# Two-layer decoder on one Trainium2 chip: the last experts' token weights spread over the partitions by DMAs, with new instruction tables

## The edit

In the last layer the weights reach all partitions by DMA. The turned weights of a group (`le_rwT`, now two buffers) are stored to a scratch of 20 x 256 float32 in device memory (`spread_weights`). Then five DMAs per group load four experts' rows each, 4 KB, into all 128 partitions (512 KB written per DMA), into a ring of five buffers. The buffers are space lent by finished stages: `ml_vB`, `sa_km` and `sa_pT`. `le.scale` reads the buffer instead of a PSUM bank. The pieces `le.spread`, `le.sel`, `r1.parts`, `r1.pturn` and `r1.pcopy` are gone. All DMAs are issued by SyncE in one order: the store, a wait for it, the loads, and the results of group j - 2 behind the second load of group j.

```diff
-    sel = g.sb("le_sel16", [3 * E, E, P], bf16)
-    rwT = g.sb("le_rwT", [E, TOK])
+    rwT = g.sb("le_rwT", [E, 2, TOK])
+    (vB, vB_free), (km, km_free), (pT, pT_free) = (g.lent[k] for k in ("ml_vB", "sa_km", "sa_pT"))
+    SIZE = C * TOK
+    wide = [(of[:, at:at + SIZE].rearrange("p (c n) -> p c n", c=C), free)
+            for of, at, free in ((vB, 0, vB_free), (vB, SIZE, vB_free), (km, 0, km_free), (km, SIZE, km_free), (pT, 0, pT_free))]
...
+        for n in range(CPG * N):
+            j, k = n // CPG, n % CPG
+            if k == 0:
+                sp.wait_ge(rwT_done, j + 1)
+                sp.dma_start(g.weights[j, :, :], rwT[:, j % 2, :]).then_inc(kept, 16)
+                sp.wait_ge(kept, 16 * (j + 1))
+            if n < RING:
+                sp.wait_ge(*wide[n][1])
+            else:
+                sp.wait_ge(xw_done, 2 * (n - RING) + 2)
+            sp.dma_start(wide[n % RING][0], g.weights[j:j + 1, C * k:C * k + C, :].to_broadcast([P, C, TOK])).then_inc(spread[n % RING], 16)
+            if k == 1 and j >= 2:
+                store(j - 2)
...
-            for e in range(2):
-                mm = pe.matmul(bank.ap[:, TOK * e:TOK * e + TOK], sel[:, 2 * pair + e, :], router.parts[:, j % 2, :], start=True, stop=True)
-            mm.then_inc(b_ready, 1)
-            bank.left = (xw_done, n + 1)
...
+    def scale(engine, n):
+        j, pair = n // PAIRS, n % PAIRS
+        k = n // 2
+        engine.wait_ge(spread[k % RING], 16 * (k // RING + 1))
...
+        if n >= XB:
+            m = n - XB
+            engine.wait_ge(down_done, m + m // PAIRS + 1)
+        engine.tensor_tensor(xw[:, n % XB, :, :], wide[k % RING][0][:, 2 * (n % 2):2 * (n % 2) + 2, :],
+                             router.xT[:, j, :].unsqueeze(1).to_broadcast([D, 2, TOK]), ALU.mult).then_inc(xw_done, 1)
```

The other half of the change is in the tables: all four are written anew, for every stage. The last words of TensorE's table, before and after:

```diff
-        le.spread.32@3 le.down.28 le.down.29 le.bias.2 le.down.30@3 le.down.31 le.down.32 le.spread.33@6 le.spread.34@0
-        le.spread.35@1 le.spread.36@2 le.down.33 le.down.34 le.spread.37@1 le.spread.38@4 le.spread.39@2 le.down.35 le.down.36
-        le.down.37 le.down.38 le.down.39 le.bias.3
+        le.down.24 le.down.25 le.down.26 le.down.27 le.down.28 le.down.29 le.bias.2 le.down.30@0 le.down.31 le.down.32 le.down.33
+        le.down.34 le.down.35 le.down.36 le.down.37 le.down.38 le.down.39 le.bias.3
```

More of the change, by code:

```diff
@@ L52 @@
-        xa.aturn.2@2 r1.pturn.0@3 xa.pturn.12@1 r1.logits.1@0 xa.pturn.13@3 le.spread.0@6 xa.values.12@5 xa.values.13
-        le.rturn.0@2 xa.pturn.14@1 xa.final.2@4 le.spread.1@3 le.spread.2@0 le.down.0@1 xa.values.14 xa.pturn.15@6 le.spread.3@4
-        le.spread.4@2 le.down.1 xa.values.15 le.spread.5@7 le.spread.6@3 le.down.2 le.spread.7@0 xa.aturn.3@6 le.down.3 le.down.4
-        r1.turn.2@2 r1.pturn.1@7 xa.final.3@4 le.spread.8@3 le.down.5 le.spread.9@7 le.down.6 le.down.7 r1.hidden.2@5 le.down.8
@@ new lines @@
+        ml.scores.2@0 sa.bias.0@5~1 ml.values.1@4 xa.vproject.1@7 r0.turn.0@0~1 r0.logits.0@7~3 se.up.0@6 ml.fturn.2@5 se.up.1@0
+        ml.qturn.3@3 ml.values.2@5 se.up.2@2 r0.pturn.0@6 ml.gates.3@4 se.spread.0@7 se.spread.1@5 se.spread.2@1 se.up.3@6
+        se.down.0@0 se.down.1 se.down.2 r0.turn.1@2 se.down.3 se.up.4@2 r0.logits.1@5 se.up.5@6 se.up.6@0 r0.turn.2@2~1
+        sa.turn.0@3 se.up.7@4 ml.scores.3@0 sa.vproject.0@7~1 xa.kproj.0@5 r0.pturn.1@6 xa.kproj.1@4 se.spread.4@7 se.spread.5@1
@@ new lines @@
+        ml.values.3@2 se.spread.6@0 ml.fturn.3@3 sa.partner.0@6 r0.logits.2@5 se.up.8@0 se.up.9@2 se.down.4@5 se.down.5 se.down.6
+        r0.pturn.2@0 se.down.7 se.spread.8@7 se.up.10@0 se.spread.9@4 se.spread.10@5 se.up.11@2 sa.project.0@4 r0.turn.3@1
+        se.down.8@0 r0.logits.3@7 se.down.9 se.down.10 se.down.11 se.up.12@2 se.up.13@6 se.up.14@0 se.up.15@4 sa.scores.0@0
+        r0.pturn.3@7 sa.turn.1@6 se.spread.12@5~1 se.spread.13@7 sa.project.1@6 sa.partner.1@4 sa.turn.2@3 sa.scores.1@0
@@ new lines @@
+        xa.pturn.11@2 xa.values.10 xa.values.11 xa.scores.6@0 r1.turn.1@7 le.rturn.0@4~3 xa.aturn.2@7 xa.final.2@5~2
+        xa.scores.7@0 r1.hidden.1@5 r1.logits.1@7~1 xa.pturn.12@6~6 xa.pturn.13@3 xa.pturn.14@7 xa.values.12@1 xa.values.13
+        xa.pturn.15@0~2 xa.values.14 le.rturn.1@0 r1.turn.2@4 xa.values.15 le.down.0@5 r1.hidden.2@2 le.down.1 r1.logits.2@2
+        xa.aturn.3@1 le.down.2 le.down.3 xa.final.3@0 le.down.4 le.down.5 le.down.6 le.down.7 le.down.8 le.down.9 le.bias.0
+        le.rturn.2@3 le.down.10@4 le.down.11 le.down.12 le.down.13 r1.turn.3@7 le.down.14 r1.hidden.3@7 le.down.15 le.down.16
@@ L84 @@
+        xa.acopy.3 r1.exp.2 le.rcopy.2 r1.xcopy.3 r1.gelu.3 r1.exp.3 le.rcopy.3
     """,
     "dve": """
[L86 to L89 removed]
@@ L90 @@
-        r0.norm.0 ml.heads.1 xa.bias.0 ml.product.2 r0.best.0 se.hid.0 r0.weights.0 ml.finish.1 se.hid.1 se.hid.2 r0.stats.1
-        se.hid.3 se.weigh.0 se.weigh.1 se.weigh.2 ml.heads.2 r0.norm.1 se.add.0 ml.finish.2 r0.stats.2 sa.stats.0 r0.norm.2
-        ml.product.3 se.hid.4 sa.norm.0 r0.best.1 r0.weights.1 se.hid.5 se.hid.6 r0.best.2 r0.weights.2 se.hid.7 ml.heads.3
-        se.weigh.4 se.weigh.5 se.weigh.6 se.hid.8 ml.finish.3 sa.rope2.0 r0.stats.3 se.weigh.8 r0.norm.3 se.add.1 sa.rope.0
@@ new lines @@
+        la.norm.3 la.rope.2 la.weigh.0 la.kvm.1 ml.casts.0 la.add.0 ml.stats.0 la.weigh.1 la.kvm.2 ml.norm.0 la.rope.3 la.weigh.2
+        la.add.1 ml.stats.1 la.kvm.3 ml.scan.0 la.add.2 ml.stats.2 xa.casts.0 ml.norm.1 sa.casts.0 ml.norm.2 la.weigh.3
+        ml.product.0 ml.scan.1 ml.scan.2 ml.heads.0 ml.product.1 ml.finish.0 r0.stats.0 la.add.3 xa.bias.0 ml.stats.3 sa.bias.0
+        r0.norm.0 ml.product.2 ml.heads.1 r0.best.0 ml.norm.3 ml.finish.1 r0.weights.0 se.hid.0 se.hid.1 ml.heads.2 se.weigh.0
@@ L988, in dve @@
             if j >= 2:
-                dve.wait_ge(part_step, 4 * (j - 1))
+                if not hidden:
+                    dve.wait_ge(part_step, 4 * (j - 1))
                 for ready in s.rw_reads(j - 2):
```

194 lines of the change are left out of this document (85 added, 109 removed).

## The computation

```python
x = x + _L0_attn_ref(_layernorm(x), ...)       # "la": linear attention, 16 heads of 8
x = x + _L0_xattn_ref(_layernorm(x), ctx, ...) # "ml": mLSTM cell over the context, 8 heads
x = x + _L0_ffn_ref(_layernorm(x), ...)        # "r0", "se": router, top 2 of 8 gated experts
x = x + _L1_attn_ref(_layernorm(x), ...)       # "sa": causal softmax attention
x = x + _L1_xattn_ref(_layernorm(x), ctx, ...) # "xa": softmax attention over the context
x = x + _L1_ffn_ref(_layernorm(x), ...)        # "r1", "le": router, top 2 of 20 linear experts
```

```python
h = jax.nn.gelu(xf @ wg1 + bg1, approximate=False)
logits = (h @ wg2 + bg2)[:, :E]                # E = 20 experts
probs = jax.nn.softmax(logits, axis=-1)
top_vals, top_idx = jax.lax.top_k(probs, K)    # K = 2
gates = zeros((N, E)).at[arange(N)[:, None], top_idx].set(top_vals)
y = sum over e of gates[:, e, None] * (xf @ We[e] + be[e])   # a lax.scan
```

## Baseline

| what | us |
|---|---|
| median of 3 runs | 285.49 (285.04 to 285.74) |
| the profiled execution, its time | 282.88 |
| its span, first to last instruction, slowest core | 280.8 |
| spans of the 8 cores | 278.1 to 280.8 |
| TensorE busy | 253.2 (90%) |
| VectorE busy | 194.8 (69%) |
| ScalarE busy | 131.8 (47%) |
| GpSimd busy | 78.2 (28%) |

### Profiler output for the unedited kernel

One profiled execution on the slowest core, in us unless ns is written; L12 is line 12 of the kernel. 1 busy time (PEld: TensorE's weight loads), 2 busy tenths in 40 slices (PEclk: granted clock), 3 DMA queues, 4 the chain that ended last, 5 costly groups with the idle time before them and its releaser, 6 DMA issues.

```text
span 280.8 us, 6596 instructions; the slowest of 8 cores (278.1 to 280.8 us)
## 1 busy us (share of the span) xinstructions
PE 253.2 (90%) x2545; PEld 192.1 (68%) x2545; DVE 194.8 (69%) x540; ACT 131.8 (47%) x244; POOL 78.2 (28%) x172
## 2 busy tenths in 40 slices
PE   0599979888999799999999999998799999899996
PEld 0266647566688568868777677676377778688785
DVE  0678895996857868668888698985943556865551
ACT  1053674428417853637767777789470012520100
POOL 6446753431132333082564022131100210110000
PEclk9999995999689999999999999999965599999999
DMA  5999000000000000000000000000000000000000
GB/s 137 244 280 313 14 4 4 0 4 0 2 0 0 2 2 1 0 2 0 2 1 2 2 4 4 2 2 2 1 2 0 4 0 0 21 0 21 0 19 21
DMA packets 6047, 7.86 MB, mean 28 GB/s; under 512 B 256, under 2 KB 5504, under 8 KB 5760
## 3 DMA queue, kind: packets, MB, share of 16 engines
q1 hardware_dynamic: 4832, 6.24, 8.0%
q10 hardware_dynamic: 1184, 1.19, 1.8%
HBM read 6.90 MB, written 0.52 MB: 26 GB/s over the span
## 4 chain that ended last, share of the span: by engine, by line
PE 66%; DVE 14%; ACT 7%; issue 7%; DMA 3%; POOL 2%; DVEq 0%; POOLq 0%; ACTq 0%
PE psum L1541 15%; PE psum L1042 7%; PE psum L1068 6%; PE psum L1374 5%; PE psum L1390 4%; PE psum L1530 4%; ACT L182 3%; PE psum L421 3%; DMA x<-in_x 3%; PE psum L1361 3%; PE psum L440 1%; PE psum L1054 1%; PE psum L1408 1%; PE psum L1315 1%; DVE ml_q_tok L312 1%
## 5 line engine op out<-in xcount | busy, mean ns | idle before, releaser
L1541 PE MATMUL psum<-pack_last,se_hid 128*128 128x128 f32 x320 | 45.5, 298 | 0.1
L1541 PEld LDWEIGHTS psum<-pack_last,se_hid 128*128 128x128 f32 x320 | 41.3, 207 | 4.7 <-issue 3.3
L1564 DVE TENSOR_TENSOR se_hid<-psum,ml_dE 128x512 f32<-128x512 f32 x40 | 26.1, 686 | 21.6 <-PE psum L1530 18.0
L182 ACT ACT_TABLE_LOAD x21 | 26.9, 1283 | 18.3 <-PE psum L892 4.6
L1042 PE MATMUL psum<-r_xT,pack_se 128*128 128x256 f32 x128 | 29.6, 383 | 1.9 <-ACT ml_kE L1195 0.8
L1042 PEld LDWEIGHTS psum<-r_xT,pack_se 128*128 128x128 f32 x128 | 23.7, 190 | 5.6 <-issue 1.8
L171 PE MATMUL psum<-idle_zeros 128*128 128x512 bf16 x29 | 10.8, 433 | 9.3 <-DMA pack_la<-in_la 8.1
L1068 PE MATMUL psum<-pack_se,se_hid 128*128 128x128 f32 x128 | 18.2, 301 | 0.0
L1068 PEld LDWEIGHTS psum<-pack_se,se_hid 128*128 128x128 f32 x128 | 17.2, 213 | 1.0 <-issue 0.8
L292 POOL TENSOR_SCALAR r_stats_var<-r_stats_mv 128x2 f32<-128x2 f32 x8 | 1.8, 220 | 53.8 <-DVE r_stats_mv L286 53.8
L951 POOL CAST r_parts<-r_rw 128x16 bf16<-128x16 f32 (+1 forms) x8 | 1.7, 208 | 47.0 <-DVE r_rw L995 47.0
(11 more groups left out here) (241 smaller groups left out, 552.7 us busy)
## 6 DMA issues: line engine op xcount, KB each, us to landing
pack_se<-in_se SPq DMA_DIRECT2D x1, 1540.0 KB, 14.9
...
pack_la<-in_la ACTq DMA_DIRECT2D x1, 648.0 KB, 7.2
x<-in_x SPq DMA_DIRECT2D x4, 128.0 KB, 8.4
...
out<-x SPq DMA_DIRECT2D x4, 128.0 KB, 1.8
```

The source lines that it names most:

```text
L182: act.preload_act_table_set(name)
L1541: mm = pe.matmul(bank.ap[:, D * k:D * k + D], xw[:, n % XB, e, P * k:P * k + P], we[:, 2 * pair + e, :], start=(pair == 0 and e == 0 and k ...
L1564: dve.tensor_tensor(xw[:, n % XB, :, :], g.bank("le.spread", n).ap.rearrange("p (e n) -> p e n", e=2), router.xT[:, j, :].unsqueeze(1).to_ ...
```

## Forecast, written ahead of the run

TensorE bounds the last layer: first down at 210 us, plus 45.1 work, 3.3 low clock and 3.5 waits ends at 261.9; 2.7 behind gives a span of 264.6. Forecast time 269.5 us, own range 265 to 274, 8-in-10 range 262 to 286.

## Timing with the edit

The kernel now needs 5.9% less time.

| | median of all, us | lowest to highest |
|---|---|---|
| before, same rounds | 285.26 | 281.88 to 285.74 |
| after | 274.93 | 267.31 to 289.04 |

The ratio of comparable executions is 0.9409, with a 95% interval of 0.9247 to 0.957. In some executions of the changed kernel one die ran at a lower clock (289.04 and 281.75 us are two); the ratio leaves them out and rests on two executions, 267.31 and 267.54 us, while the median takes in all. The profiled execution took 267.31 us, with a span of 265.3 us. Mine were 266.7 and 264.6.

A forecast was written before the change was run, and what follows sets the result against it.

The forecast's parts named there:

- What bounds, and TensorE's work: Last layer: TensorE stays the bound, with 45.1 us of work, 40 downs at 0.89 us each among it.
- Start and clock: Last layer: first down at 210 us; a short low-clock stretch of about 7 us around it, 3.3 us lost.
- low as long as before: Rival, last layer: clock low for 18 us, 9 lost instead of 3.3, a time of 275; chance 0.12.
- The path of group 3: Turn, copy, store, first load and scale of group 3's weights: 6.2 us against 7.8, cover left 1.6 us.
- Waits: Last layer: 3.5 us of TensorE waits for VectorE's routers, first scales and exponentials behind table loads.
- The rate of the loads, and the price if the cover goes: Loads at 318 GB/s take 1.65 us each and hide behind two downs; if not, DMAs set the pace.
- end = 220.2 + 20 t: Span in us if the last layer's 20 loads, t us each, set the pace; meets the old 280.8 at t = 3.0.
- The 3.5 us for each change of group: Gap between groups if loads set the pace: store 1.8, next load's bytes 1.4, the rest 0.3 us.
- what would make the forecast wrong: One sign named: a 20 KB store takes many us behind queued loads, so group 3 starts late.
- The rival on the slow side: Last layer's loads: all partitions reading the same 4 KB is slow; t over 3.0 us makes the kernel slower; chance 0.18.
- The rule on aliasing that I weighed: Skill's case of copies at 4 MiB pitch running at 103 GB/s; for these loads t = 5.1 us, span 322 us.
- What costs nothing: Dropped GpSimd and ScalarE pieces, scales from SBUF at 0.69 us, rewritten earlier tables: 0, and 2 us either side.

The follow-up runs named there:

- The experiments with zeros: Extra zero matmuls on TensorE: eight in the kernel before, 277.58 us, ratio 0.9705; nine in the kernel after, 263.08 us, ratio 0.9231.

## Review

### Why the prediction was right, and where it missed

The time and its range held, and the main part of the mechanism: the spreads and their breaks are gone, and TensorE still sets the pace. From the first down to the end of the last bias the slowest core needs 45.85 us now and needed 67.1 before (210.97 to 278.07). Of the 21.2 us between them, 10.7 are the spreads and an estimated 7.3 the low clock, which lay on the downs until 225.6 us; the rest is breaks and small pieces. The first down came 5.5 us later than before. That core 2's span came within 0.7 us of the forecast is luck in part, since misses cancelled: the start was 6.5 us late, against 3.3 us of clock, 1.3 of work and 1.4 of waits that did not come.

**What bounds, and TensorE's work.** Right. 45.85 us from the first down to the end of the last bias, less two waits, are 43.8 of work; the forecast had 45.1. Ten downs in a row take 9.20 us, 0.90 each beyond the first, where I had 0.89.

**Start and clock.** This step failed in place and size. I put the low stretch at 7 us around the first downs, since dense downs would end it soon, and the first down at 210 us. On the slowest core it came in two parts, 10.2 us from 194.3 us on and 3.4 us from 207.9 us on, at the end of the cross attention, and was over when the downs began. A third, 6.8 us long, lay at 92 us. At half the clock these 20.5 us cost an estimated 10.2 us, which is what lies between core 2's first down, 216.5 us, and core 0's, 206.4 us, without any of them. So the first down came 6.5 us late, and nothing was lost in the downs; without the low clock it would have come sooner than my 210. In length, 13.7 us in two parts lie between my 7 and the 18 of the rival "low as long as before", a little nearer to the rival. The experiments with zeros price the stretch at 3% in the old kernel (0.9705) and about 2% in the new (0.9231 against 0.9409, intervals that overlap); that half of the change's 5.9% could be had without the change I had not said.

**The path of group 3.** This step failed too. I summed 6.2 us against a cover of 7.8. The path took 9.2 us: the store 1.33 instead of 1.8, but the first load 6.49 instead of 3.0. I had built that load from the landing of a 128 KB store and a rate. The cover was 8.0 us, and TensorE waited 1.26 us where I had 1.6 left over. It cost little because the new tables turn the weights eight to ten downs ahead; at three to five, in the old order, waits of 14.8 us and the low clock behind them made the kernel slower than before. The 6.49 us are the longest of the 32 first loads in this profile, whose median is 4.4.

**Waits.** I allowed 3.5 us and 2.1 came. VectorE waited 3.9 us for the first load of group 3, where I had said that its scales would wait for downs.

**The rate of the loads, and the price if the cover goes.** A rate of 318 GB/s was a fair mean between 205 to 312 with a busy neighbour and 364 to 389 without. But end = 220.2 + 20 t was too kind: with twice the bytes, t = 3.3 us, it gives 286, and the spans were 298.5 to 309.7. The 3.5 us for each change of group was the term at fault: with t = 3.3 a group should take 20 us, and on the slowest core 24.9 and 24.3 us passed from store to store. The store alone took up to 7.3 us of it behind queued loads, where I had 1.8. I had named such a store as what would make the forecast wrong.

**Repeated reads.** The rival on the slow side is refuted: different rows give the same ratio, and one core reads one row at up to 424 GB/s. The rule on aliasing that I weighed (the Trainium skill, "DMA: Bandwidth & Descriptors", section "Latency and other measured facts"), by which one load would take an estimated 5.1 us at 103 GB/s, is not what these loads show: one core read at 418 to 424 GB/s.

**What costs nothing.** Scales from SBUF take 0.687 us, as from PSUM. For the new tables of the earlier stages I took 0, and the run with the old code shows no gain from them. But they moved the clock, which I had not counted: before, the slowest core was at the low clock for 13.7 us ahead of 80 us (41 to 48 and 72 to 79 us); after, core 2 has 3.4 us there, at 24 us.
